# The second image's mean addition in the output stage: from ScalarE to GpSimd

## The diff under test

The addition of the mean to tile 1 leaves ScalarE's instruction stream, where it stood behind the factors of the next group, and becomes a `tensor_scalar` in GpSimd's stream, which had nothing to do in this stage. It waits for the same semaphore and raises the same one. Nothing else is touched.

```diff
@@ scalar
-            def add_mean(p):
-
-                act.wait_ge(s["t_done"], TILES * (p + 1))
-                at = x1_tile(p, 1)
-                nc.scalar.activation(at, at, ACT.Identity, bias=kept_of(At(None, group_at(p)), K_MEAN + 1))\
-                    .then_inc(s["out1_ready"], 1)
-
-            gain(0)
-            for p in range(1, GROUPS):
+            for p in range(GROUPS):
                 gain(p)
-                add_mean(p - 1)
-            add_mean(GROUPS - 1)
@@ gpsimd
+            def add_mean(p):
+
+                pool.wait_ge(s["t_done"], TILES * (p + 1))
+                at = x1_tile(p, 1)
+                nc.gpsimd.tensor_scalar(at, at, kept_of(At(None, group_at(p)), K_MEAN + 1), None, ALU.add)\
+                    .then_inc(s["out1_ready"], 1)
+
+            for p in range(GROUPS):
+                add_mean(p)
```

## The computation

```python
def reference(x, conv_w, conv_b, h0):
    x = x + _L0_conv_ref(_gn(x), conv_w, conv_b, h0)   # 3x3 convolution and a recurrence over the steps
    return x + _L1_conv_ref(_gn(x))

def _gn(v, G=32, eps=1e-5):                            # groups of two channels
    ...
    return ((g - m) / jnp.sqrt(s + eps)).reshape(v.shape)

def _L1_conv_ref(x):
    m = x.sum(axis=1) != 0                             # one mask value for each pixel
    ...
    inv = 1.0 / jnp.sqrt(var + EPS)                    # over the whole batch, for each channel
    xn = x * inv[None, :, None, None]
    out = jnp.where(m[:, None, :, :], xn, x)
    ...
```

## Baseline

| what | value |
|---|---|
| median of 3 runs | 1884.0 us (1883.93 to 1884.33) |
| profiled execution: time, span | 1884.77 us, 1883.0 us |
| busy: PE, DVE, ACT, POOL | 89%, 87%, 64%, 43% of the span |
| POOL, two tensor inputs, 128x1024: L681, L690 | 2138 ns, 2813 ns mean of one |
| first factor of the output stage (L650) starts | 1598.08 us |
| last fetched group lands, last mean addition (L658) starts | 1839.97 us, 1842.59 us |

### Profiler output for the unedited kernel

How to read it: one execution, slowest core, us unless ns; L and a number is a source line. 1 busy time by engine, 2 the same in 40 slices (tenths; PEclk the granted TensorE clock), 3 DMA queues, 4 the chain that set the end, 5 groups by cost and what they waited for, 6 DMA issues and landing times.

```text
span 1883.0 us, 65779 instructions
## 1 busy us (share of the span) xinstructions
PE 1678.1 (89%) x28468; PEld 851.3 (45%) x28468; DVE 1633.3 (87%) x2758; ACT 1202.5 (64%) x1220; POOL 816.3 (43%) x534
## 2 busy tenths in 40 slices
PE   5999999999999999999999999999999994666430
PEld 2555555555555555555555555555555552000000
DVE  5799999999999999999999999999999986998661
ACT  3566666666666666666666666666666653999660
POOL 3555555555555555555555555555555442000000
PEclk9999999999999999999999999999999996555555
DMA  8355545554554455444444545556444225999999
GB/s 180 92 137 137 136 136 136 136 135 117 136 136 131 132 136 136 136 134 133 131 133 130 133 129 133 136 136 148 92 92 92 59 70 179 324 423 423 424 423 391
DMA packets 100246, 317.97 MB, mean 169 GB/s; under 512 B 11104, under 2 KB 45024, under 8 KB 86688
## 3 DMA queue, kind: packets, MB, share of 16 engines
q1 hardware_dynamic: 100000, 314.13, 55.3%
HBM read 191.92 MB, written 122.16 MB: 167 GB/s over the span
## 4 chain that ended last, share of the span: by engine, by line
PE 82%; DMA 7%; ACT 5%; DVE 2%; issue 1%; POOL 0%; SPq 0%; ACTq 0%; DVEq 0%; POOLq 0%
PE conv L469 78%; PE sums L481 3%; DMA out_dram<-X 3%; DMA X<-x_dram 2%; ACT F L650 2%; ACT S L650 2%; ACT X L658 1%; DMA out_dram<-XL 1%; DMA XL<-x_dram 1%; DMA XA<-in_x 0%; DVE X L944 0%; DMA MB<-mask_dram 0%; DVE XL L944 0%; DVE wst L875 0%; ACT Y L593 0%
## 5 line engine op out<-in xcount | busy, mean ns | idle before, releaser
L469 PE MATMUL conv<-XH,wst 64*64 64x496 f16 (+3 forms) x18432 | 1037.0, 373 | 3.0 <-DVE wst L875 2.6
L469 PEld LDWEIGHTS conv<-XH,wst 64*64 64x64 f16 x18432 | 545.7, 107 | 472.0 <-issue 54.7
L690 POOL TENSOR_TENSOR X<-X,H 128x1024 f32<-128x1024 f32 x128 | 360.0, 2813 | 668.1 <-DVE H L805 668.1
L469 PE MATMUL conv<-XL,wst 64*64 64x496 f16 (+3 forms) x9216 | 536.7, 373 | 0.8 <-issue 0.6
L469 PEld LDWEIGHTS conv<-XL,wst 64*64 64x64 f16 x9216 | 276.1, 107 | 216.8 <-issue 4.6
L582 ACT ACTIVATE S<-conv,both 128x1024 f32<-128x1024 f32 x128 | 154.0, 1203 | 294.2 <-PE conv L469 293.4
L572 ACT ACTIVATE F<-conv,both 128x1024 f32<-128x1024 f32 x128 | 154.1, 1204 | 263.8 <-PE conv L469 263.8
L821 DVE SCALAR_TENSOR_TENSOR Y<-MB,Y 128x1024 f32<-128x1024 f16 x128 | 285.6, 2269 | 1.8 <-DMA MB<-mask_dram 1.8
L681 POOL TENSOR_TENSOR XL<-XN,XH 128x1024 f16<-128x1024 f32 x128 | 270.8, 2138 | 6.9 <-ACT XH L564 6.9
L538 PE MATMUL conv<-MA,wst 32*128 32x512 f16 x256 | 131.1, 616 | 104.1 <-ACT F L650 50.3
L800 DVE TENSOR_TENSOR Tc<-Tc,S 128x1024 f32<-128x1024 f32 x128 | 156.8, 1225 | 59.5 <-ACT Tc L583 58.9
(11 more groups left out here) (119 smaller groups left out, 1260.7 us busy)
## 6 DMA issues: line engine op xcount, KB each, us to landing
X<-in_x SPq DMA_DIRECT2D x128, 512.0 KB, 6.5
x_dram<-X SPq DMA_DIRECT2D x52, 1024.0 KB, 6.1
out_dram<-X SPq DMA_DIRECT2D x80, 512.0 KB, 16.1
XA<-in_x SPq DMA_DIRECT2D x128, 256.0 KB, 7.4
MB<-mask_dram SPq DMA_DIRECT2D x128, 256.0 KB, 4.1
X<-x_dram SPq DMA_DIRECT2D x28, 1024.0 KB, 17.3
Y<-x_dram SPq DMA_DIRECT2D x6, 1024.0 KB, 17.3
out_dram<-Y SPq DMA_DIRECT2D x12, 512.0 KB, 16.1
```

Source lines behind the costliest of these rows:

```text
L469: last = mm(to, wst[rows_of(from_half), TAPS * wpart + tap, outs], source, start=(n == 0), stop=(n == len(PASSES) - 1))
L690: nc.gpsimd.tensor_tensor(at, at, pixels(H, h), ALU.add).then_inc(s["x1_ready"], 1)
```

## On the chip

About level: a run takes 0.25% more time than it did.

The changed kernel takes 1889.24 us (median of 16 executions, 1886.57 to 1896.6), the kernel before 1884.36 us (16 executions, 1882.1 to 1887.52). The ratio is 1.0025 with a 95% interval of 1.0016 to 1.0033: slower by a quarter of a per cent, 4.9 us by the medians. The profiled execution of the changed kernel has a span of 1887.9 us.

A forecast was written before the change was run, and what follows sets the result against it. Transfers were taken to bound the output stage, arithmetic counting only until the DMA queue is full. Contention there, 2 to 5 us, likeliest about 2 us of loss, gave 1885.8 us, range 1882.8 to 1890.5.

The forecast's parts named there:

- the contention of the two engines: First four to eight groups of the output stage: GpSimd's additions slow VectorE, losing 2 to 5 us, about 2 likeliest.
- What sets the end: Output stage: 64 MB of output and 44 MB of refetches at 423 GB/s; arithmetic counts only in the first 30 us.
- The last addition: End of the output stage: the last group's addition is hidden, as stores waiting in the queue continue 40 us beyond it.
- What ScalarE's relief brings: Start of the output stage: VectorE becomes the limit, at best 0.17 us a group, 1.4 us over some eight groups.
- What GpSimd costs VectorE: Output stage: one GpSimd addition costs VectorE 0.5 to 1 us, so a group takes 3.55 to 4.05 us.
- Its own terms: Output stage's start: a group takes 0.3 to 0.8 us more than now, over the first four to eight groups.
- how long the addition itself takes: GpSimd in the output stage: two-input operations take 2.14 and 2.81 us, so the addition should fit in a group's 3 us.
- The strongest way to the other side: Output stage: GpSimd additions need 4.4 us or more, 64 groups over 280 us, queue empties, about 1892 us; no own chance.
- The price of contention: Taken from the loop: VectorE's masking product takes 1.22 us with GpSimd idle, 2.27 us on average with GpSimd beside it.

## Review

### Why the prediction was right in its direction and too small in its size

**What was forecast.** 1885.8 us in a range of 1882.8 to 1890.5 us, with the highest chance, 0.68, on a change within 0.2%. The measured 1889.24 us lie in the range, but a loss of a quarter of a per cent is the outcome that was given 0.26. That the range held it is in part luck: the only loss in its sum was the contention of the two engines, and about half of the measured loss, by the estimate below, came from a late first store, which the sum left out.

**What happened.** The change made the kernel slower by 4.9 us because each group's output became ready later and less often in the first 40 us of the output stage, while the DMA queue was not yet full. With GpSimd adding the mean for the first eight groups alone, and ScalarE for the other 56, the kernel took 1889.2 us, all of the loss of the changed one (1889.24 us); with GpSimd on the other 56 alone it took 1883.89 us, no loss (the kernel before: 1883.84 us beside these runs). Two parts make up the loss. The first store was issued 2.67 us late; a kernel that only made every addition later, and the first store by 2.20 us, with all additions left on ScalarE, lost 2.2 us. And a group took 4.14 us instead of 3.22; a kernel that had GpSimd work beside VectorE on data that nobody reads, with the first store as early as before, lost 2.0 us. At one microsecond of loss for each of delay, 2.67 and 2.0 us are 4.7 of 4.9 us; the single parts are uncertain by some 1.7 us each, so the agreement is closer than the measurements warrant. That the ramp is the cause is shown; how the loss splits is shown only roughly.

**What sets the end: right.** The prediction said that the transfers set the end and that arithmetic counts only until the queue is full. From 1640 us on both kernels move 423 GB/s, with VectorE busy all the time in the new one. The prediction read this from 329 GB/s at 1610 us against 423 later; the DMA share beside them was 1.01 and 1.02, so it was the bytes and not the share that told the ramp. The last addition is hidden too, as forecast, but less deeply: GpSimd ends at 1866.1 us, the span at 1887.9 us, so the reserve of queued stores has shrunk from about 39 us (ScalarE's last addition ended at 1843.7 us of 1883.0) to 22 us.

**What ScalarE's relief brings: never put to the test.** At best 1.4 us was forecast, if VectorE became the limit at its 3.05 us a group. It took 4.14 us, so ScalarE now waits for VectorE, and no gain could come of it.

**What GpSimd costs VectorE: right in kind, a little too small.** The prediction priced one addition at 0.5 to 1 us of VectorE's time; it was 1.09 us (4.14 - 3.05). It forecast 2 to 5 us of loss from this, and the part that was isolated was 2.0 us. Its own terms, 0.33 to 0.83 us over four to eight groups, give 1.3 to 6.6 us, so the stated 2 to 5 is narrower than its working.

**The step that failed: how long the addition itself takes.** The prediction argued from GpSimd's two-input operations of the same size, 2.14 and 2.81 us, that an addition with one tensor input fits in a group's 3 us, and then left its length out of the sum. Beside VectorE the additions took 3.27 and 4.40 us in turn, and with VectorE idle still 2.84 us, longer than the two-input subtraction's 2.14, where ScalarE's took 1.17 us. They did keep pace, at 3.83 us on average in groups of 4.14 us; what counted was the first one. The Trainium skill (GPSIMD Engine Reference, section 4.1) calls GpSimd's one-input work "roughly line-rate"; the 2.84 us beside VectorE's 1.28 us for a product of the same size, and 0.75 us for the same addition, do not agree. Since the first store waits for the first addition, this length moved the start of the whole stream of transfers. The first addition took 4.39 us, 2.84 of its own and 1.55 more beside a busy VectorE, against ScalarE's 1.16, and it started 0.56 us earlier: the missing term was 2.67 us, and it turns the forecast's loss of 2 us into the measured one.

**The strongest way to the other side** named a GpSimd that needs 4.4 us or more for each addition, so that the queue runs empty. One addition in two took 4.40 us, but the next took 3.27, and at 4.14 us a group the queue kept its reserve. The kernel was slower by the ramp, not by this.

**A mean that hid two kinds.** The price of contention was taken from the mean of the loop's masking product, 2.27 us against 1.22 with GpSimd idle. The same products singly, in the kernel before, tell more (the first two lines give a group's smallest, median and largest ns, the others are a timeline):

```profile
L821 DVE SCALAR_TENSOR_TENSOR Y<-MB,Y x128: 1210/1222/3397, 92.4 to 1592.1; 128x1024 f32<-128x1024 f16 x128
...
L690 POOL TENSOR_TENSOR X<-X,H x128: 2342/2378/3294, 45.4 to 1570.1; 128x1024 f32<-128x1024 f32 x128
```

```profile
1004.87 1.21 DVE L821 SCALAR_TENSOR_TENSOR Y<-MB,Y 128x1024 f32<-128x1024 f16 x1
1005.03 3.29 POOL L690 TENSOR_TENSOR X<-X,H 128x1024 f32<-128x1024 f32 x1 [1.15 <-DVE H L805]
...
1006.01 3.38 DVE L821 SCALAR_TENSOR_TENSOR Y<-MB,Y 128x1024 f32<-128x1024 f16 x1
```

Neither product takes 2.27 us. GpSimd's operation starts 0.16 us into the first one, which is not lengthened (1.21 us); the next lasts 3.38 us, 2.17 longer, nearly the 2.31 us for which GpSimd's operation lies beside it (1006.01 to 1008.32), and GpSimd's operation ends as the long product has 1.1 us left, nearly its whole length. GpSimd's own took 3.29 us where half of its line took 2.34 to 2.38, so the mean of 2.81 us, which the prediction used too, also hid two kinds. It looks as if the two take turns here by whole operations, though no run tried it. The Trainium skill (GPSIMD Engine Reference, section 1) states that GpSimd shares its memory interfaces with VectorE, with contention where VectorE has two inputs there; the trace agrees, with 3.38 against 1.21 us here and 3.25 against 2.48 us for a pair of products in the output stage.

### What to carry to other kernels

Where a stage ends up bound by transfers, look at its ramp: until the queue is full, the time from the stage's first instruction to its first store and the pace of the first few groups count (here 2.20 us of delay cost 2.2 us, uncertain by 1.7), and later ones not at all as long as stores wait in the queue, whatever the profile's chain of waits says (here it ran back over VectorE through the whole stage). A helper engine that is idle is not free: price the moved operation by its own latency in front of the first store, and by what it takes from the engine that shares its memory path. And ask a group's mean for its smallest and largest before you reason from it.

### What the runs showed of the hardware that was not expected

- GpSimd's addition of a value for each partition to a 128x1024 f32 tile takes 2.84 us alone, more than its two-input subtraction of the same size with an f16 result (2.12 to 2.16 us over 128 of them) and than the shortest of its two-input additions with an f32 result (2.34 us), both taken in the loop. Why one input costs more than two stays open.
- Beside it VectorE lost 1.09 us for each such addition, under half of its 2.84 us, while the loop's two-input GpSimd addition cost a masking product 2.17 us in the pair shown. With products and a one-input addition on VectorE the additions alternate between 4.40 and 3.27 us. The first of them runs from 1601.88 to 1606.27 us, and a whole pair of VectorE's products starts and ends within it (1602.36 to 1605.61). So the two engines do not simply take turns by whole operations here; the rule of sharing was not tried further.
